# A mixture of experts on one core: expert outputs scattered to token order inside the expert stage, plain loads at the combination, and constants and clearing of other stages moved to other engines

### What is the reference?

```python
xt = x.reshape(T, D)                                   # T = 4096, D = 256
top_p, top_i = lax.top_k(softmax(xt @ gate_w), 2)
for k in range(2):
    e, w = top_i[:, k], top_p[:, k]
    pos = position of the token among those that chose e as choice k
    keep = pos < cap                                   # cap = 640
    buf = zeros((E, cap, D)).at[e, pos].set(xt * keep) # rows in expert order
    h = gelu(einsum('ecd,edf->ecf', buf, w1) + b1)     # f = 1024
    y = einsum('ecf,efd->ecd', h, w2) + b2
    y = y + einsum('ecr,erd->ecd', gelu(einsum('ecd,edr->ecr', buf, wd)), wu)
    out = out + y[e, min(pos, cap - 1)] * keep * w     # back in token order
out = out + 0.2 * shared_expert(xt)
x = x + gb * out
```

### What does the change do?

The table of expert rows is made two columns wider (258 instead of 256); the two more hold, as integers, the two places 2t and 2t+1 of the token in an output table in token order, and 8192 (out of bounds) in rows that no token takes. In the expert stage VectorE copies these indices out of each block's loaded rows, and GpSimd sends the result of each block from SBUF straight to its tokens' places, by two indirect transfers of 128 rows, in the middle of the next block's work (behind the second and the fifth hidden tile), where before the sync engine stored the block in expert order. Entries out of bounds are left out by the transfer; the output table is cleared by one transfer of 8 MB during the shared-expert stage. The last block's two transfers follow the last block. The combination stage loads each batch by one plain transfer of 1 MB, even batches from the sync engine's queue, odd ones from ScalarE's.

In other stages: the constant parts of the attention tiles are set by VectorE instead of GpSimd; the masks of the second attention and the constants of both output projections are loaded from ScalarE's queue; the loads of the next expert's weights are issued in its predecessor's first block; and five groups of matmuls whose result is not used (`fill`), at the start of the second attention, of both output projections, of the feed-forward and of the expert stage, are left out.

```diff
@@ -44,6 +44,8 @@
...
+WIDE = D + TOP
+NOWHERE = TOP * T
@@ -805,10 +807,6 @@
...
             def _(pool):
-                for u in range(SLOTN):
-                    for t in range(TILES):
-                        pool.memset(kx[u][ROW * t + 32:ROW * (t + 1), :], 1.0).then_inc(s_clear, 1)
-                pool.wait_ge(s_clear, TILES * SLOTN)
@@ -1005,6 +1003,9 @@
...
             def _(dve):
+                for u in range(SLOTN):
+                    for t in range(TILES):
+                        dve.memset(kx[u][ROW * t + 32:ROW * (t + 1), :], 1.0).then_inc(s_clear, 1)
@@ -1088,9 +1089,6 @@
...
             def _(pool):
-                for u in range(SLOTN):
-                    pool.memset(kx[u][SHIFT:P, :], 1.0).then_inc(s_clear, 1)
-                pool.wait_ge(s_clear, SLOTN)
@@ -1143,11 +1141,7 @@
...
                 sp.wait_ge(s_clear, CLEARED)
-                load(0)
-                for dst, name in ((identb, "identb"), (mask_first, "mask_first"), (mask_later, "mask_later"),
-                                  (mask_own, "mask_own"), (mask_prev, "mask_prev")):
-                    sp.dma_start(dst[:, :], ins[name]).then_inc(s_mask, 16)
-                for n in range(1, SLOTN):
+                for n in range(SLOTN):
@@ -1238,7 +1232,6 @@
...
-                fill(pe, k, bank(("top", 0))[:, :], 5)
@@ -1273,6 +1266,9 @@
...
             def _(act):
+                for dst, name in ((identb, "identb"), (mask_first, "mask_first"), (mask_later, "mask_later"),
+                                  (mask_own, "mask_own"), (mask_prev, "mask_prev")):
+                    act.dma_start(dst[:, :], ins[name]).then_inc(s_mask, 16)
...
@@ -1360,13 +1358,15 @@
...
                     load(sp, u, u)
-                    if u == 0:
-                        sp.dma_start(spread[:, :, :, :], ins[f"spread{L.n}"]).then_inc(s_w, 16)
-                        sp.dma_start(wo[:, :, :], ins[f"wo{L.n}"]).then_inc(s_w, 16)
...
+            @block.scalar
+            def _(act):
+                act.dma_start(spread[:, :, :, :], ins[f"spread{L.n}"]).then_inc(s_w, 16)
+                act.dma_start(wo[:, :, :], ins[f"wo{L.n}"]).then_inc(s_w, 16)
...
@@ -1609,7 +1607,9 @@
...
         ps_r = [ps(f"row_ps_r{w}", [P, QT, D]) for w in range(2)]
-        zero = sb("row_zero", [P, BLOCK // P * D])
+        zero = sb("row_zero", [P, BLOCK // P, WIDE])
+        token = sb("row_token", [P, TT, TOP], I32)
+        s_token = k.sem("row_token_in")
@@ -1621,18 +1621,21 @@
...
                 sp.dma_start(gate_w[:, :, :], ins["gate_w"]).then_inc(s_gate, 16)
+                sp.dma_start(token[:, :, :], ins["token"]).then_inc(s_token, 16)
...
                     sp.dma_start(k.slots[n * BLOCK:(n + 1) * BLOCK, :].rearrange("(p r) d -> p (r d)", p=P),
-                                 zero[:, :]).then_inc(s_zeroed, 16)
+                                 zero[:, :, :].rearrange("p r d -> p (r d)")).then_inc(s_zeroed, 16)
...
                 pool.memset(ones[:, :], 1.0).then_inc(s_ones, 1)
-                pool.memset(zero[:, :], 0.0).then_inc(s_zero, 1)
+                pool.memset(zero[:, :, 0:D], 0.0).then_inc(s_ones, 1)
+                pool.wait_ge(s_ones, 2)
+                pool.memset(zero[:, :, D:WIDE].bitcast(I32), NOWHERE).then_inc(s_zero, 1)
@@ -1684,7 +1687,7 @@
...
-                    act.copy(h_rows[:, QT * b:QT * (b + 1), :], ps_r[b % 2][:, :, :]).then_inc(s_kept, 1)
+                    act.copy(h_rows[:, QT * b:QT * (b + 1), 0:D], ps_r[b % 2][:, :, :]).then_inc(s_kept, 1)
@@ -1703,6 +1706,8 @@
...
                 norm.dve_diag(dve, 1)
+                dve.wait_ge(s_token, 16)
+                dve.tensor_copy(h_rows[:, :, D:WIDE].bitcast(I32), token[:, :, :])
...
@@ -1727,6 +1732,8 @@
...
+        zero = sb("shr_zero", [P, 2 * D])
+        s_zero, s_zeroed = k.sem("shr_zero"), k.sem("shr_zeroed")
@@ -1791,10 +1798,17 @@
...
                     sp.dma_start(raw[:, :], ins["exp_" + name][0:1].rearrange("o p a n -> p (o a n)")).then_inc(s_raw, 16)
+                    if w == 0:
+                        sp.wait_ge(s_zero, 1)
+                        sp.dma_start(y_rows[:, :].rearrange("(n p r) d -> p n (r d)", p=P, r=2),
+                                     zero[:, :].rearrange("p (o n) -> p o n", o=1).broadcast_to([P, T // P, 2 * D]))\
+                          .then_inc(s_zeroed, 16)
+                sp.wait_ge(s_zeroed, 16)
...
+                pool.memset(zero[:, :], 0.0).then_inc(s_zero, 1)
@@ -1986,8 +2000,6 @@
...
                 dve.sem_inc(s_slot, 1)
-                link(dve.tensor_scalar(pos[:, :, :], pos[:, :, :], float(CAP - 1), None, ALU.min))
-                link(dve.tensor_tensor(slot_from[:, :, :], slot[:, :, :], pos[:, :, :], ALU.add))
@@ -2015,7 +2027,9 @@
...
-        rows = [sb(f"exp_rows{v}", [P, R, D]) for v in range(2)]
+        rows = [sb(f"exp_rows{v}", [P, R, WIDE]) for v in range(2)]
+        index = [sb(f"exp_index{v}", [P, R, TOP], I32) for v in range(2)]
+        s_index, s_taken = k.sem("exp_index"), k.sem("exp_taken")
...
@@ -2081,26 +2096,23 @@
...
                     for n, u, j, v, half in blocks(i):
-                        sp.wait_ge(s_t, n + 1)
+                        sp.wait_ge(s_index, n + 2)
                         load_rows(n + 2, v)
-                        sp.wait_ge(s_yb, n + 3)
-                        sp.dma_start(y_rows[ds(n * BLOCK, BLOCK), :].rearrange("(r p) d -> p r d", p=P),
-                                     y[v][:, :, :]).then_inc(s_yout[v], 16)
-                        sp.wait_ge(s_yout[v], 16 * half + 16)
+                        if j == 0 and (u == 0 or more):
+                            load_weights(2 * i + u + 1, 1 - u)
+                        sp.wait_ge(s_yout[1 - v], 16 * R * half + 16 * R)
                         sp.sem_inc(s_yfree, 1)
-                        if j == NB - 1 and more:
-                            load_weights(2 * i + u + 2, u)
-                sp.sem_inc(s_yfree, 2)
+                sp.sem_inc(s_yfree, 1)
...
                     load_rows(u, u)
-                load_weights(1, 1)
...
                     sp.wait_ge(s_rows[v], 16 * (NBLOCK // 2) + 16)
+                sp.wait_ge(s_yout[1], 16 * R * (NBLOCK // 2) + 16 * R)
@@ -2147,9 +2159,7 @@
...
-                fill(pe, k, ps_h[0][:, 0:BLOCK], 4)
                 turn(0, 0, 0)
-                fill(pe, k, ps_h[0][:, 0:BLOCK], 6)
@@ -2205,12 +2215,25 @@
...
+                def send(n, j, v, r):
+                    if r == 0:
+                        pool.wait_ge(s_index, n + 3)
+                        pool.sem_inc(s_taken, 1)
+                    c = (R * j + r) // (CAP // P)
+                    pool.indirect_dma_start(
+                        out=y_rows[:, :], out_offset=bass.IndirectOffsetOnAxis(ap=index[v][:, r, c:c + 1], axis=0),
+                        in_=y[v][:, r, :], in_offset=None, bounds_check=TOP * T - 1,
+                        oob_is_err=False).then_inc(s_yout[v], 16)
...
                                                ALU.subtract).then_inc(s_hid_low, 1)
+                            if f in SEND:
+                                send(n - 1, (j - 1) % NB, 1 - v, SEND.index(f))
@@ -2222,9 +2245,14 @@
...
                 pair(E // 2 - 1, False)
+                for r in range(R):
+                    send(NBLOCK - 1, NB - 1, 1, r)
...
             def _(dve):
+                def keep_index(v):
+                    dve.tensor_copy(index[v][:, :, :], rows[v][:, :, D:WIDE].bitcast(I32)).then_inc(s_index, 1)
@@ -2235,8 +2263,10 @@
...
-                dve.sem_inc(s_yb, 2)
+                dve.memset(y[1][:, :, :], 0.0).then_inc(s_yb, 2)
+                dve.memset(index[1][:, :, :], NOWHERE).then_inc(s_index, 1)
                 keep_x(0, 0)
+                keep_index(0)
@@ -2258,9 +2288,11 @@
...
-def phase_combine(k, weight, slot_from, y_rows, out):
+                        dve.wait_ge(s_yfree, n + 2)
+                        keep_index(1 - v)
...
+def phase_combine(k, weight, y_rows, out):
@@ -2272,19 +2304,21 @@
...
         with nc.Block() as block:
-            @block.gpsimd
-            def _(pool):
-                for t in range(TT):
-                    for c in range(TOP):
-                        pool.indirect_dma_start(
-                            out=got[:, t, c, :], out_offset=None, in_=y_rows[:, :],
-                            in_offset=bass.IndirectOffsetOnAxis(ap=slot_from[:, c, t:t + 1], axis=0)).then_inc(s_got[t // QT], 16)
+            def load(eng, b):
+                first = TOP * S * b
+                eng.dma_start(got[:, QT * b:QT * (b + 1), :, :].rearrange("p q c d -> p q (c d)"),
+                              y_rows[first:first + TOP * S, :].rearrange("(q p c) d -> p q (c d)", p=P, c=TOP))\
+                   .then_inc(s_got[b], 16)
+            @block.scalar
+            def _(act):
+                for b in range(1, B, 2):
+                    load(act, b)
...
                 def mixed(b, v):
```

(25 more changed lines are left out.)

### What did one profiled run look like?

The page is one execution under the profiler, slowest core; times in us unless marked ns, Lnnn a source line. Parts: engine busy times, 40 slices in busy tenths (PEclk is TensorE's granted clock), DMA queues, the critical chain, the costliest instruction groups (busy, mean ns, idle before and its releaser), DMA issues. The chain is left out here.

```text
span 2626.0 us, 43958 instructions
## 1 busy us (share of the span) xinstructions
PE 2288.5 (87%) x16112; PEld 1465.5 (56%) x16112; DVE 1677.1 (64%) x2622; ACT 1205.4 (46%) x1731; POOL 869.1 (33%) x1226
## 2 busy tenths in 40 slices
PE   7868888888887899999885998889999999999951
PEld 4412212212221577776553776476778999999951
DVE  4969999999995533333873665465334666666634
ACT  2328888888886043442332333035453434343310
POOL 2531111111100022222453111015723666666656
PEclk9969999999999999999996999899999999999975
DMA  5642222222222100000233443341201222222124
GB/s 198 203 154 64 70 68 69 69 67 71 66 71 77 45 1 0 0 0 24 85 120 109 133 134 113 111 171 37 100 32 66 79 79 78 79 78 77 41 62 152
DMA packets 164919, 213.68 MB, mean 81 GB/s; under 512 B 24785, under 2 KB 123761, under 8 KB 161649
## 3 DMA queue, kind: packets, MB, share of 16 engines
q1 hardware_dynamic: 158576, 194.21, 23.0%
q0 software_dynamic: 6144, 16.79, 2.1%
HBM read 110.14 MB, written 99.61 MB: 80 GB/s over the span
## 5 line engine op out<-in xcount | busy, mean ns | idle before, releaser
L1012 DVE TENSOR_REDUCE att_top<-att_ps_m 128x1 f32<-128x512 f32 x1024 | 635.4, 683 | 28.4 <-PE att_ps_m L922 27.3
L998 ACT ACTIVATE att_prob<-att_ps_s 128x1024 f32<-128x1024 f32 x512 | 502.9, 1024 | 93.9 <-PE att_ps_s L940 93.9
L922 PE MATMUL att_ps_m<-att_kx,att_qx 56*128 56x512 bf16 x1024 | 330.7, 392 | 85.8 <-DVE att_top L1012 73.9
L2212 POOL TENSOR_TENSOR exp_hid_low<-exp_hid,exp_hid_high 128x256 fp32r<-128x256 f32 x320 | 244.9, 789 | 236.0 <-DVE exp_hid_high L2244 236.0
L940 PE MATMUL att_ps_s<-att_qx,att_kx 59*128 59x512 bf16 x1024 | 318.8, 386 | 2.1 <-ACT att_prob L998 1.8
L922 PEld LDWEIGHTS att_ps_m<-att_kx,att_qx 56*128 56x128 bf16 x1024 | 81.4, 93 | 420.4 <-DVE att_top L1012 349.4
L952 PE MATMUL att_ps_o<-att_prob,att_v 128*32 128x512 f32 x2048 | 273.6, 606 | 0.8 <-ACT att_prob L998 0.5
L2244 DVE CAST exp_hid_high<-exp_hid 128x256 fp32r<-128x256 f32 x320 | 133.7, 431 | 127.4 <-ACT exp_hid L2177 126.0
L856 POOL TENSOR_TENSOR att_neg<-att_zero,att_top 128x16 f32<-128x16 f32 x64 | 14.1, 221 | 543.3 <-DVE att_top L1012 543.3
L2177 ACT ACTIVATE exp_hid<-exp_ps_h,exp_b 128x256 f32<-128x256 f32 x320 | 152.1, 475 | 81.2 <-PE exp_ps_h L140 73.6
L1557 POOL TENSOR_TENSOR ffn_hid_low<-ffn_hid,ffn_hid_high 128x512 fp32r<-128x512 f32 x64 | 84.0, 1312 | 296.5 <-ACT ffn_hid_high L1535 296.5
(11 more groups left out here) (314 smaller groups left out, 5831.7 us busy)
## 6 DMA issues: line engine op xcount, KB each, us to landing
o_rows<-att_o SPq DMA_DIRECT2D x96, 256.0 KB, 2.2
att_qx<-q_parts SPq DMA_DIRECT2D x128, 112.0 KB
exp_w<-in_exp_w SPq DMA_DIRECT2D x14, 1024.0 KB
q_parts<-prj_parts SPq DMA_DIRECT2D x16, 768.0 KB, 3.7
att_qx<-q_parts SPq DMA_DIRECT2D x32, 384.0 KB
expert_rows<-row_zero SPq DMA_DIRECT2D x42, 256.0 KB, 3.5
exp_rows<-expert_rows SPq DMA_DIRECT2D x42, 256.0 KB
expert_out<-exp_y SPq DMA_DIRECT2D x40, 256.0 KB
```

Of the source, the lines that this page charges most:

```text
L922: pe.matmul(bank(step)[:, :], qx[u][lo:lo + DOT, jj, q * P:(q + 1) * P], kx[u][lo:lo + DOT, :], start=True, stop=True).then_inc(s_unit, 1)
L998: act.activation(prob[:, kt % 2, HALF * half:HALF * (half + 1), :], ps_s[half][:, :, :], ACT.Exp, scale=SCALE).then_inc(s_prob, 1)
L1012: dve.tensor_reduce(top[n % 2][:, col:col + 1], bank(("top", UNITS * n + m))[:, :], AX.X, ALU.max).then_inc(s_top, 1)
L2212: pool.tensor_tensor(hid2[v][1][:, f, :], hid[f % KEEP][:, :], hid2[v][0][:, f, :].bitcast(FP32), ALU.subtract).then_inc(s_hid_low, 1)
```

### How fast was the old version?

| What | Value |
|---|---|
| median of 3 runs | 2629.59 us |
| the profiled execution's own time | 2627.84 us |
| its span | 2626.0 us |
| PE busy over the span | 2288.5 us (87%) |
| DVE busy over the span | 1677.1 us (64%) |
| POOL (GpSimd) busy over the span | 869.1 us (33%) |
| mean granted TensorE clock | 0.95 of 2.4 GHz |
| first indirect load of the combination | at 2533.7 us, so the stage lasts some 92 us |
| memsets of the attention tiles on POOL | 8 x 518 ns from 160.1 us (first layer), 4 x 520 ns from 1414.5 us (second) |
| first loads behind them | at 165.4 us and at 1417.2 us |

### Faster or slower?

Change in run time: +2.6%.

The changed kernel takes 2696.64 us (median of 4, 2690.63 to 2698.34) against 2629.62 us before (median of 4): a ratio of 1.026, 95% interval 1.024 to 1.028. It is 67 us slower.

A forecast was written before the change was run, and what follows sets the result against it. GpSimd's queue was taken to bound the combination, TensorE the expert stage. 2630 - 36 (combination) + 4 (sends) - 4 (attention starts) = 2594 us, between 2572 and 2610, with a chance of 0.94 for faster.

The forecast's parts named there:

- those 80 us: Combination stage: 64 indirect loads on GpSimd, 0.96 us each with 0.30 us of issue between them, taken off the stage.
- a floor of 48: Combination: VectorE's own work of 34.5 us, some 7 us for first batches, some 6 us of last turn and store.
- 199 and 300: Combination: GB/s for 12.6 MB of plain loads and stores, taking 63 us at 199 or 42 at 300.
- 100 us of sends: Expert stage: 80 issues of 1.25 us on GpSimd, nearly all hidden in its 236 us wait; 2 us allowed.
- TensorE bounds the stage: Expert stage: hidden activations wait 73.6 us for TensorE but 7.6 for GpSimd, so the sends are nearly all hidden.
- a slower kernel: Expert stage: sends delay GpSimd's low halves and reach TensorE, 40 blocks x 2.5 us = 100 us against 36; chance 0.04.
- 2694 us: Time forecast for the slower case, in which the sends' delay of the low halves reaches TensorE.
- The last block's sends cost 2 us ahead of the barrier: End of expert stage: the last block's two sends come ahead of the barrier, 2 us allowed.
- The stages ahead gain 3 to 5 us: Starts of the attention stages: earlier memsets and second queues give 3 to 5 us.
- counted as nothing: Attention stages without the filling matmuls begin sooner but perhaps at half clock; no gain put in the sum.

### Why was the prediction wrong?

**The main cause.** The change puts two indirect sends, of 1.06 and 0.99 us with 0.16 us of issue ahead of each, between the eight low halves that GpSimd makes in every block of the expert stage. These low halves are a chain that TensorE consumes as it goes: first to last they took 6.6 us and take 9.4, the block of 256 rows takes 16.10 us instead of 13.20, and 39 blocks cost 112.9 us. Some 92 of these are the delay itself, and some 21 are TensorE's clock, which fell to 1.2 GHz for a while in 14 of the 39 blocks. With the same sends issued behind the eighth low half the kernel took 2589.4 us, against 2696.6 as changed and 2629.4 before. So the place of the sends in GpSimd's order costs 107 us, and without it the change is 40 us faster than before.

**Step by step:**

- *GpSimd's queue bounds the combination, and plain loads take those 80 us away.* Right. The stage fell from 93.0 to 43.5 us. Mis-sized: the forecast had 56 us, with a floor of 48, and 36 saved; 49.5 were. The loads and stores ran at 289 GB/s where 199 and 300 had been bounds, the first batch was there 7.5 us after its issue, and from then on VectorE was never short of data. That floor took VectorE's work as 34.5 us; it was busy 31.8, and part of that fell within the 6 us that the floor adds for the last turn and store.
- *GpSimd waits 236 us for VectorE in the expert stage, so 100 us of sends are nearly all hidden; 2 us are allowed.* This is the step that failed. The idle time was real, but in the kernel before it lay ahead of the first of a block's eight low halves (4.0 us in the block from 2120 us), and between them only 0.23 us at a time, while the sends were placed between them. The sum of idle time over a stage doesn't tell where in the cycle it lies. After the change GpSimd still waits 242.5 us for VectorE, and TensorE, which before did not wait for the low halves, waits 56 us for them.
- *TensorE bounds the stage.* Nearly so, with little to spare. One send among the low halves raised the mean block to 14.05 us, from 13.57 with both behind; two raised it to 16.10. The prediction did name this as the way to a slower kernel, 100 us for two sends of 1.25 us in 40 blocks, and had the mechanism right there, but gave a slower kernel a chance of 0.04. That its 2694 us lie 3 us from the measured time is partly luck: the blocks cost 113 us and not 100, a fifth of it by the clock, and the combination gave back 49.5 and not 36.
- *The clock in the expert stage* was not in the sum. TensorE's granted clock over 2010 to 2520 us was 1.00 before and 0.96 after. In the block from 2101 us of the changed kernel TensorE is busy 0.7 us of 2 from 2110 us, waiting for low halves, and then runs from 2113.6 to 2117 us at 1.2 GHz; that block takes 16.9 us, and the one ahead of it, with the same waits of 1.4 us in all and the clock at 1.00, takes 15.4. The clock fell in 14 of 39 blocks, which at 1.5 us each is 21 us. With fills of a scratch tile of 1.05 us in place of the sends, no wait for a low half was over 0.6 us, the clock fell in one block of 39 and the mean block was 14.73 us; with fills of 1.48 us these waits reached 1.4 us, the clock fell in 13 and the mean block was 16.05 us. Why it falls in one block and not in the next no run tells: in the kernel before, TensorE was busy 0.75 of the 2 us from 2132 us, and the clock stayed at 1.00. The Trainium skill, page "TensorE: Matmul & The Clock Gate", section "What's actually happening", says that the throttled clock is the default state and that activity releases it; the trace agrees as far as it goes, with 0.50 granted behind the sparse stretch and 1.00 again behind matmuls without a gap.
- *The last block's sends cost 2 us ahead of the barrier.* 7.8 us. From the end of the last send's issue at 2637.3 us to the first load of the combination at 2645.3 it is 8.0 us; with no sends at all it is 1.9 us from the last block's result to the combination, against 11.9.
- *The stages ahead gain 3 to 5 us.* 12.4 us. With the unused matmuls put back the expert stage began 4.3 us later again, so some 4 us, counted as nothing, belong to them; the edits behind the other 8 us were not tried one by one. What was gained there was partly given back in the first block, 4.0 us; 2.5 of those are there without any sends too (19.1 us from TensorE's first turning of rows to the first result, against 16.6 before), and their cause stays open.

**The sum as measured:** -49.5 (combination) - 12.4 (stages ahead) + 4.0 (first block) + 112.9 (39 blocks) + 7.8 (last sends) = +62.8 us of span, where the forecast had -36 - 4 + 4 = -36.

**What was ruled out.** Not the traffic as such, nor its landing, nor the waits for it: with the same transfers issued behind the low halves the block is 13.57 us, and a kernel that sends nothing but holds GpSimd for 1.48 us at each of the two places, so that the low halves again take 9.4 us, has a block of 16.05 us. Whether a send beside them also slows the low halves (858 ns on average, 789 before, 786 with the fills) stays open. Not the index copies, the wider rows or the later weight loads: without sends the block is 13.26 us. Not a lack of GpSimd's time as such: behind the low halves the same sends fit, but for 9.4 us of waits at changes of expert.

### What carries over to other kernels?

Work that is moved onto an idle engine must be held against the order of that engine's work inside one cycle of the loop, not against its idle time over the stage: lay one block of the timeline beside the place of the new instruction, and ask who consumes what stands behind it. Put such work behind the last thing that the bottleneck engine still needs from the queue. Where the consumer is TensorE at nearly full load, don't price a delay in proportion: the first send between the low halves cost 17 us here and the second 90, as the first was partly hidden, the second was not, and TensorE's clock began to fall in some blocks (21 us).

### What did the runs show of the hardware?

- An indirect send from SBUF to DRAM lands late. 8.0 us pass from the end of its issue on GpSimd to the start of the next stage, of which the barrier is at most the 1.9 us that the kernel without sends shows; with the sends behind the low halves it is 7.9 us (2539.5 to 2547.4). The last indirect load of the kernel before, also 128 rows of 1 KB, was used 1.7 us after its issue had ended (2614.6 to 2616.3 us). Why the send takes so much longer no run here tells. The Trainium skill, page "DMA: Bandwidth & Descriptors", section "Anatomy of one DMA — SWDGE (gpsimd) path", puts the fixed cost of such a transfer at about 2.0 us, most of it the receipt of the write, and adds that this can be surprisingly long where the target is HBM; the load, 1.7 us, is near its figure, the send takes longer than it, and the measurement decides.
- VectorE's subtraction of 128x512 values (`exp_x_low`) took 2.77 us beside a 2.58 us subtraction on GpSimd in the kernel before, and 0.69 us in the kernel with both sends behind the low halves, where a send was running on GpSimd in that place:

```profile
2127.66 2.77 DVE L2235 TENSOR_TENSOR exp_x_low<-exp_x,exp_x_high 128x512 fp32r<-128x512 f32 x1
```

```profile
2122.01 0.69 DVE L2263 TENSOR_TENSOR exp_x_low<-exp_x,exp_x_high 128x512 fp32r<-128x512 f32 x1
```

The Trainium skill, page "SBUF — State Buffer", section "SBUF: two separate sides", says that the port pair shared by VectorE and GpSimd is locked for a whole instruction, for a VectorE operation with two SBUF inputs only against a GpSimd operation that reads SBUF. The first row agrees with it, and by the second the send did not hold VectorE. The wait is not on the path in either kernel: the next thing that VectorE does is to wait for TensorE.

- A fill on GpSimd holds up VectorE's casts from SBUF to SBUF more than a send does. The 320 casts of 128x256 values to the high halves took 431 ns on average in the kernel before, 504 with two sends a block between the low halves, 857 with two fills of 1.05 us there and 972 with two of 1.48 us.
